# Key and query parts stored once and repeated by the loads, two buffers of parts, and the last projection between the first heads' scores

### What is the reference?

```python
x = x + attention(layernorm(x))            # x is (4, 512, 512) f32; 32 heads of 16
x = x + w_down @ (silu(w_gate @ y) * (w_up @ y))   # y = layernorm(x), inner size 1376

def attention(x):
    q, k, v = split(x @ w_attn + b_attn)
    scores = q @ k.T / 16 + slope[head] * (key_pos - query_pos)
    scores = where(key_pos <= query_pos, scores, -inf)
    return softmax(scores) @ v @ w_proj + b_proj
```

### What was edited?

`stack_k` and `stack_q` in DRAM hold three parts instead of six repeated blocks. The loads repeat a part by a stride of zero, with the 16 elements of a head outermost and the repeats inside, so that the rows of a part come in another order in `k_st` and `q_st`, the same in both. The parts have two buffers, the second laid over tiles that are used later (`quotients`, `x1`). `stack` is cut into `store` and `stack`, and `store(0)` stands ahead of weight chunks 4 and 5. The ten warm matmuls ahead of the last group's projection are gone, and that projection is issued six matmuls at a time between the scores of heads 0 to 3; the values' projection follows in eight heads instead of twelve. The mask's rows get a semaphore of their own.

```diff
@@ -103,8 +103,8 @@
 
 
 def kernel_body(nc, x_d, xo_d, w_d, bqk_d, bv_d, bp_d, mqk_d, mkq_d, ident_d, sel_d, qrows_d, krows_d, out_d):
-    stack_q = nc.dram_tensor("stack_q", [G, TERMS, P, OWN], BF16, kind="Internal").ap()
-    stack_k = nc.dram_tensor("stack_k", [G, TERMS, P, S], BF16, kind="Internal").ap()
+    stack_q = nc.dram_tensor("stack_q", [G, 3, P, OWN], BF16, kind="Internal").ap()
+    stack_k = nc.dram_tensor("stack_k", [G, 3, P, S], BF16, kind="Internal").ap()
     with ExitStack() as ctx:
         def sb(name, shape, dt=F32):
             return ctx.enter_context(nc.sbuf_tensor(name, shape, dt))
@@ -142,9 +142,15 @@
         sel_raw = pt[:, TT * D:TT * D + 4 * P].rearrange("p (q a m) -> p q a m", q=2, a=2)
         b_qk = sb("b_qk_sb", [P, 2 * G])
         b_v = sb("b_v_sb", [P, G])
-        q_part = sb("q_part", [P, 3, OWN], BF16)
+        quotients = sb("quotients", [P, 2 * OWN])
+        inverse, attn = quotients[:, 0:OWN], quotients[:, OWN:2 * OWN]
+        x1 = sb("x1", [P, QT, D])
+
+        q_part = [sb("q_part", [P, 3, OWN], BF16)[:, :, :],
+                  quotients[:, 0:3 * OWN // 2].bitcast(BF16).rearrange("p (i s) -> p i s", i=3)]
         warm = sb("warm", [P, S], BF16)
-        k_part = sb("k_part", [P, 3, S], BF16)
+        k_part = [sb("k_part", [P, 3, S], BF16)[:, :, :],
+                  x1[:, :, :].rearrange("p t d -> p (t d)")[:, 0:3 * S // 2].bitcast(BF16).rearrange("p (i s) -> p i s", i=3)]
         q_rest = sb("q_rest", [P, OWN])
         k_rest = sb("k_rest", [P, S])
         b_proj = k_rest
@@ -158,9 +164,6 @@
         mt = sb("mt", [2 * 4 * QT, 2, P], BF16)
         pv_hi = sb("pv_hi", [P, PV_RING, OWN], F32R)
         pv_lo = sb("pv_lo", [P, PV_RING, OWN], F32R)
-        inverse = sb("inverse", [P, OWN])
-        attn = sb("attn", [P, OWN])
-        x1 = sb("x1", [P, QT, D])
 
 
         x_in = [sem(f"x_in{t}") for t in range(TT)]
@@ -169,6 +172,7 @@
         bias_in = sem("bias_in")
         mask_in = sem("mask_in")
         rows_in = sem("rows_in")
+        steps_in = sem("steps_in")
         small_in = sem("small_in")
         xo_in = sem("xo_in")
         zeroed = sem("zeroed")
@@ -191,8 +195,8 @@
         part2_done = sem("part2_done")
         part3_dve = sem("part3_dve")
         part3_pool = sem("part3_pool")
-        q_stored = sem("q_stored")
-        k_stored = [sem(f"k_stored{i}") for i in range(3)]
+        q_stored = [sem(f"q_stored{u}") for u in range(2)]
+        k_stored = [[sem(f"k_stored{u}_{i}") for i in range(3)] for u in range(2)]
         stacked = [sem(f"stacked{g}") for g in range(G)]
         v_done = sem("v_done")
         v_copied = sem("v_copied")
@@ -243,15 +247,13 @@
             else:
                 eng.wait_ge(part3_pool, 2 * (g - THIRD_BY_DVE) + c + 1)
 
-        def third_part(eng, c, done):
-            part, rest = ((k_part, k_rest), (q_part, q_rest))[c]
+        def third_part(eng, g, c, done):
+            part, rest = ((k_part[g % 2], k_rest), (q_part[g % 2], q_rest))[c]
             eng.tensor_tensor(part[:, 2, :], rest[:, :], part[:, 1, :], ALU.subtract).then_inc(done, 1)
 
         def store_keys(eng, g, i):
 
-            r, m = K_ROWS[i]
-            eng.dma_start(stack_k[g, r:r + m].rearrange("r p s -> p r s"),
-                          k_part[:, i:i + 1, :].broadcast_to([P, m, S])).then_inc(k_stored[i], 16)
+            eng.dma_start(stack_k[g, i], k_part[g % 2][:, i, :]).then_inc(k_stored[g % 2][i], 16)
 
         def qk_bank(g, c):
 
@@ -316,26 +318,25 @@
                     chunk_split(sp, n - RAW)
                 sp.dma_start(w_raw[:, n % RAW, :], w_d[n]).then_inc(raw_in[n % RAW], 16)
 
-            def stack(g):
-
-                heads = slice(g * HG, (g + 1) * HG)
-
-                def load_keys(i):
-                    r, m = K_ROWS[i]
-                    sp.wait_ge(k_stored[i], (g + 1) * 16)
-                    sp.dma_start(k_st[r * HD:(r + m) * HD, heads, :],
-                                 stack_k[g, r:r + m].rearrange("r (e h) s -> (r e) h s", h=HG)).then_inc(stacked[g], 16)
-
+            def store(g):
                 third_parts_made(sp, g, 0)
                 store_keys(sp, g, 2)
                 third_parts_made(sp, g, 1)
+                sp.dma_start(stack_q[g].rearrange("r p s -> p r s"), q_part[g % 2]).then_inc(q_stored[g % 2], 16)
+
+            def stack(g):
+
+
+                heads = slice(g * HG, (g + 1) * HG)
+                for i, (r, m) in enumerate(K_ROWS):
+                    sp.wait_ge(k_stored[g % 2][i], (g // 2 + 1) * 16)
+                    sp.dma_start(k_st[r * HD:(r + m) * HD, heads, :],
+                                 stack_k[g, i].rearrange("(e a h) s -> e a (h s)", a=1, h=HG).broadcast_to([HD, m, HG * S])
+                                 ).then_inc(stacked[g], 16)
+                sp.wait_ge(q_stored[g % 2], (g // 2 + 1) * 16)
                 for r, m in K_ROWS:
-                    sp.dma_start(stack_q[g, r:r + m].rearrange("r p s -> p r s"), q_part[:, 0:m, :]).then_inc(q_stored, 16)
-                for i in range(len(K_ROWS)):
-                    load_keys(i)
-                sp.wait_ge(q_stored, (g + 1) * 48)
-                sp.dma_start(q_st[0:ROW_X, heads, :],
-                             stack_q[g].rearrange("r (e h) s -> (r e) h s", h=HG)).then_inc(stacked[g], 16)
+                    sp.dma_start(q_st[r * HD:(r + m) * HD, heads, :],
+                                 stack_q[g, 0:m].rearrange("r (e h) s -> e r (h s)", h=HG)).then_inc(stacked[g], 16)
 
             for t in range(TT):
                 sp.dma_start(x_tok[:, t, :], x_d[t]).then_inc(x_in[t], 16)
@@ -347,13 +348,17 @@
             load_chunk(2)
             load_chunk(3)
             sp.dma_start(mask_qk[:, :], mqk_d).then_inc(mask_in, 16)
+            store(0)
             load_chunk(4)
             load_chunk(5)
             stack(0)
+            store(1)
             load_chunk(6)
             stack(1)
+            store(2)
             load_chunk(7)
             stack(2)
+            store(3)
             load_chunk(8)
             stack(3)
             load_chunk(9)
@@ -388,14 +393,14 @@
             pool.dma_start(q_st[ROW_X:ROW_X + EXTRA, :, :], qrows_d).then_inc(rows_in, 16)
             for stack, at, n in ((k_st, 0, S), (q_st, S, OWN)):
                 pool.dma_start(stack[ROW_X + EXTRA:K_EXP, :, :], mkq_d[:, at:at + n].rearrange("r (a s) -> r a s", a=1).broadcast_to(
-                    [STEPS, H, n])).then_inc(rows_in, 16)
+                    [STEPS, H, n])).then_inc(steps_in, 16)
             pool.dma_start(ident_b[:, :], ident_d).then_inc(small_in, 16)
             pool.dma_start(sel_raw[:, :, :, :], sel_d).then_inc(small_in, 16)
 
             def third_parts(g):
                 for c in range(2):
                     pool.wait_ge(part2_done, 2 * g + c + 1)
-                    third_part(pool, c, part3_pool)
+                    third_part(pool, g, c, part3_pool)
 
             def low(n):
                 low_part(pool, n, w_lo_pool)
@@ -415,8 +420,8 @@
             zero = pool.to_reg(0.0)
             low(3)
             third_parts(2)
+            third_parts(3)
             low(6)
-            third_parts(3)
             low(7)
             for h in range(H):
                 select_keys(h)
@@ -439,13 +444,11 @@
 
             def parts(g):
 
-                for c, (part, rest) in enumerate(((k_part, k_rest), (q_part, q_rest))):
+                for c, (part, rest) in enumerate(((k_part[g % 2], k_rest), (q_part[g % 2], q_rest))):
                     act.wait_ge(qk_done, 2 * g + c + 1)
-                    if g and c == 0:
-                        for s in k_stored:
-                            act.wait_ge(s, g * 16)
-                    if g and c == 1:
-                        act.wait_ge(q_stored, g * 48)
+                    if g >= 2:
+                        for s in (k_stored[g % 2], q_stored[g % 2:g % 2 + 1])[c]:
+                            act.wait_ge(s, g // 2 * 16)
                     act.activation(part[:, 0, :], qk_bank(g, c)[:, 0:part.shape[2]], ACT.Identity,
                                    bias=b_qk[:, (1 - c) * G + g:(1 - c) * G + g + 1]).then_inc(part1_done, 1)
                     if c == 0:
@@ -500,19 +503,19 @@
             high(2)
             parts(0)
             high(3)
+            parts(1)
             high(4)
-            parts(1)
             high(5)
             parts(2)
+            parts(3)
             act.wait_ge(small_in, 32)
             act.copy(sel[:, :, :, :], sel_raw[:, :, :, :]).then_inc(sel_cast, 1)
             act.wait_ge(zeroed, 4)
             copy_values(0)
+            act.wait_ge(rows_in, 32)
+            place_maxima(0)
+            copy_values(1)
             high(6)
-            copy_values(1)
-            act.wait_ge(rows_in, 64)
-            place_maxima(0)
-            parts(3)
             copy_values(2)
             high(7)
             copy_values(3)
@@ -591,7 +594,7 @@
```

(40 more changed lines are left out.)

### Where does the old version spend its time?

The page is one execution under the profiler, slowest core; times in us unless marked ns, Lnnn a source line. Parts: engine busy times, 40 slices in busy tenths (PEclk is TensorE's granted clock), DMA queues, the critical chain, the costliest instruction groups (busy, mean ns, idle before and its releaser), DMA issues.

```text
span 174.0 us, 2927 instructions; the slowest of 8 cores (165.4 to 174.0 us)
## 1 busy us (share of the span) xinstructions
PE 154.2 (89%) x1069; PEld 111.4 (64%) x1069; DVE 103.4 (59%) x254; ACT 75.0 (43%) x120; POOL 68.1 (39%) x109
## 2 busy tenths in 40 slices
PE   7879999495989777968999999798999999999992
PEld 2358886373556444534555666374899999999981
DVE  1789302343699999996569786476772454451223
ACT  2086520430146286729346747122773464641110
POOL 1591050000036275366576999603065054510000
PEclk9999999995699999997599999999999999999999
DMA  6899997899797998998303031500046427000003
GB/s 151 238 290 236 124 281 207 174 273 273 181 319 182 183 308 227 185 352 331 126 1 125 1 112 50 193 14 0 0 135 225 147 102 240 5 0 0 0 0 121
DMA packets 15405, 26.58 MB, mean 153 GB/s; under 512 B 2619, under 2 KB 10331, under 8 KB 15003
## 3 DMA queue, kind: packets, MB, share of 16 engines
q1 hardware_dynamic: 10608, 22.62, 45.7%
q0 software_dynamic: 1840, 1.13, 5.2%
q10 hardware_dynamic: 2944, 2.66, 4.9%
HBM read 21.99 MB, written 5.24 MB: 157 GB/s over the span
## 4 chain that ended last, share of the span: by engine, by line
PE 44%; DMA 24%; POOL 12%; DVE 11%; SPq 3%; issue 2%; ACT 2%; ACTq 1%; DVEq 0%
PE bank L718 20%; PE st_ps L718 10%; DMA stack_q<-q_part 6%; DMA stack_k<-k_part 5%; POOL pt L411 5%; DMA q_st<-stack_q 5%; PE bank L798 5%; DMA w_raw<-weights 4%; POOL w_lo L303 4%; DMA pt<-x 3%; PE st_ps L779 3%; PE bank L840 2%; DVE w_lo L303 2%; PE st_ps L825 2%; DVE bank L604 2%
## 5 line engine op out<-in xcount | busy, mean ns | idle before, releaser
L303 POOL TENSOR_TENSOR w_lo<-w_raw,w_hi 128x1024 fp32r<-128x1024 f32 x14 | 34.2, 2442 | 28.4 <-ACT w_hi L438 28.4
L604 DVE CUSTOM_DVE_ANT_0 bank<-bank,mask_qk_sb 128x512 f32<-128x512 f32 x64 | 34.3, 577 | 11.4 <-PE bank L798 11.0
L477 ACT ACTIVATE pt<-st_ps 128x640 f32<-128x640 f32 x32 | 22.3, 705 | 14.8 <-PE st_ps L825 13.9
L438 ACT CAST w_hi<-w_raw 128x1024 fp32r<-128x1024 f32 x22 | 23.1, 1048 | 7.6 <-DMA w_raw<-weights 7.1
L798 PE MATMUL bank<-k_st,q_st 97*128 97x512 bf16 x64 | 18.7, 362 | 6.0 <-DVE mx L604 3.0
L411 POOL TENSOR_SCALAR_AFFINE_SELECT pt<-pt 128x128 f32<-128x128 f32 x64 | 18.9, 324 | 11.8 <-ACT pt L477 11.6
L303 DVE TENSOR_TENSOR w_lo<-w_raw,w_hi 128x1024 fp32r<-128x1024 f32 x11 | 14.5, 1328 | 9.2 <-ACT w_hi L438 9.2
L718 PE MATMUL st_ps<-xT,w_hi 128*128 128x256 f32 x96 | 18.2, 284 | 0.0
L825 PEld LDWEIGHTS st_ps<-q_st,k_st 113*128 113x128 bf16 x128 | 11.5, 101 | 9.5 <-issue 3.4
L825 PE MATMUL st_ps<-q_st,k_st 113*128 113x256 bf16 (+3 forms) x128 | 14.9, 243 | 2.4 <-ACT pt L477 1.9
L724 PE MATMUL st_ps<-warm 128*128 128x512 bf16 x55 | 14.9, 424 | 1.6 <-POOL v_all L382 1.3
(11 more groups left out here) (109 smaller groups left out, 260.1 us busy)
## 6 DMA issues: line engine op xcount, KB each, us to landing
w_raw<-weights SPq DMA_DIRECT2D x25, 512.0 KB, 6.2
stack_k<-k_part ACTq DMA_DIRECT2D x4, 384.0 KB, 9.8
k_st<-stack_k SPq DMA_DIRECT2D x4, 384.0 KB, 5.4
q_st<-stack_q SPq DMA_DIRECT2D x4, 384.0 KB, 7.1
pt<-x SPq DMA_DIRECT2D x4, 256.0 KB, 4.0
stack_k<-k_part ACTq DMA_DIRECT2D x4, 256.0 KB, 9.5
k_st<-stack_k SPq DMA_DIRECT2D x4, 256.0 KB, 5.4
stack_q<-q_part SPq DMA_DIRECT2D x4, 192.0 KB, 5.9
```

The source lines that it names most:

```text
L303: eng.tensor_tensor(w_lo[:, n % SLOTS, :], w_raw[:, n % RAW, :], w_hi[:, n % SLOTS, :].bitcast(F32), ALU.subtract).then_inc(done, 1)
L438: act.copy(w_hi[:, n % SLOTS, :], w_raw[:, n % RAW, :]).then_inc(w_hi_done, 1)
L477: act.activation(pt_h[h % PT_RING], st_ps[h % 2][:, 0:ST_W], ACT.Exp, scale=1.0 / HD).then_inc(exp_done, 1)
L604: dve.tensor_tensor_reduce(out, out, mask_qk[:, S - n:S], 1.0, NEG, ALU.add, ALU.max, mx[:, h % 4, t:t + 1]).then_inc(maxed, 1)
```

### How long did it take before?

| | |
|---|---|
| time, median of 3 runs | 174.62 us (173.46 to 174.8) |
| profiled execution: its time; span of its slowest core (core 5) | 175.76 us; 174.0 us |
| spans of the eight cores | 165.4 to 174.0 us |
| granted clock, core 5; the other cores | 0.961; 0.970 to 1.000 |
| busy on core 5: TensorE, VectorE, ScalarE, GpSimd | 154.2, 103.4, 75.0, 68.1 us |
| warm matmuls (L724), 55 | 14.9 us, mean 424 ns |
| DMA packets; bytes; under 2 KB | 15405; 26.58 MB; 10331 |
| HBM read; written | 21.99 MB; 5.24 MB |

### What was expected?

The DMA engines bound the kernel from 21 to 41.3 us (0.90 to 1.02 busy); 174.6 less 4.2 (3.2 weight wait, about 1.5 slow clock, less 0.5 later start) gave 170.4; predicted 170.3 us, range 165.5 to 174.6.

### Did it help?

Run time went up by 2.9%.

| | before | after |
|---|---|---|
| time, median of 4 runs each | 174.71 us | 179.48 us |
| ratio, 95% interval | | 1.0286 (1.0229 to 1.0343) |
| spans of the eight cores | 165.4 to 174.0 us | 173.4 to 177.7 us |
| granted clock of the cores | 0.961 to 1.000 | 0.932 to 0.951 |
| first score, mean of the cores | 40.2 us | 41.6 us |

The kernel became slower by 2.9%. Nearly all of it arises ahead of the first exponential: that comes 5.3 us later in the mean of the cores, and the way from there to the end is 0.7 us longer. Of the 5.3 us, 1.4 lie ahead of the first score (the first matmul of the scores) and 3.8 between it and the first exponential. The fast cores lost most: core 0 went from 165.9 to 175.6 us, core 6 from 165.4 to 173.4, while core 5, the slowest in both, went from 174.0 to 177.7 us.

What follows compares the result with a forecast made beforehand.

Steps and rivals of the forecast that it cites:

- That group 0 would land 5 us earlier: Before the first score: 1.2 MB less at 0.24 MB per us moves group 0's landing from 41.3 to about 36 us.
- That the moved work would only turn into idle TensorE: First score to first exponential: 22.2 us becomes 28 with the 5.8 us projection; first exponential at 64 instead of 63.4.
- 26.4 us: Ahead of the last projection: TensorE reaches it there, 33.0 less ten warm matmuls of 424 ns less 2.3 us idle.
- strongest way to the other side: Group 0's loads share DMA with weights 4 and 5, TensorE starts cold, end at 177 us; slower by over 1%: 0.14.
- That 4.7 us would be won later: After the first exponential: ScalarE's 3.2 us weight wait and about 1.5 us of slow clock go, less 0.5 for later start.
- 1.5 us of slow clock: TensorE after its idle stretch near the weight wait: clock of 0.76 for 14 us; about 1.5 us of this is won.

### Why was the prediction wrong?

The forecast was 170.3 us, faster by over 1%; the kernel took 179.48 us against 174.71.

**Main cause.** The change moves the last projection, 24 matmuls, and drops ten warm ones, from ahead of the first score to behind it. The first score waits for a round trip through DRAM (store the parts, load them in another order), and it came at 40.2 us before and 41.6 us after in the mean of the cores. Before, TensorE filled that wait and stood for at most 2.4 us of it; after, it is idle for 10.5 to 15.6 us, and the projection is added to the stretch behind, from the first score to the first exponential, which grew from 21.0 to 24.9 us. With TensorE's old order put back alone the time was that of the kernel before (ratio 1.003, 0.998 to 1.008); with the new order alone put into the kernel before it was 1.037 (1.031 to 1.043).

**That group 0 would land 5 us earlier: the step that failed first.** The prediction took the bytes ahead of the landing of the first eight heads' keys and queries (group 0), 1.2 MB less, and divided them by the mean rate, 0.24 MB per us; this moved the first score from 41.3 to 36 us. It came at 42.4 us on that core, 5. Both factors were off. The busy times of core 5 from 14 us to the landing, of the kernel before and then after:

```profile
14.00:41.13 27.13, 22.44 (x98) 17.67 (x96) 9.59 (x13) 8.48 (x12) 2.40 (x1) 0.97 1.03 227
14.00:42.25 28.25, 15.61 (x69) 12.96 (x67) 11.71 (x17) 11.14 (x17) 4.50 (x4) 0.80 1.22 199
```

These are 6.15 and 5.61 MB, so 0.54 MB less and not 1.2: with two buffers the next group's stores went out earlier, and the loads of its keys came ahead of the landing, issued from 35.2 us where it had been 42.1. And the rate was not constant. The first 14 us of this, before:

```profile
14.00:28.00 14.00, 14.00 (x63) 12.08 (x62) 6.01 (x8) 5.34 (x7) 2.40 (x1) 1.00 1.18 220
```

and after:

```profile
14.00:28.00 14.00, 14.00 (x63) 11.90 (x62) 8.46 (x13) 7.37 (x12) 3.47 (x3) 1.00 1.40 145
```

This stretch moved 1.05 MB less, most of it not by the halved stores but because weight chunks 4 and 5, issued at 11.7 and 15.3 us before, are now issued at 21.7 and 22.3 us, behind the first stores. As these bytes went away, the rate fell from 220 to 145 GB/s and the DMA share rose from 1.18 to 1.40, and the store of the query parts, half as large, took 10.5 us instead of 11.2. The time belonged to the 1.1 MB of mask, slope, identity and selection loads on GpSimd's queue, in packets of some 600 bytes: with four of these moved behind group 0, that store took 3.2 to 5.8 us on the eight cores instead of 7.5 to 11.3. The Trainium skill, DMA: Bandwidth & Descriptors, section Issuing engines are not separate DMA queues, says that transfers of ScalarE, SyncE and GpSimd run on the same 16 DMA engines and interleave whoever started them; the trace agrees, by that shorter store of SyncE's queue. The load behind the store had the two weight chunks beside it, which the change had put between stores and loads: with them behind the loads the last load took 4.7 to 6.9 us instead of 7.1 to 10.6, and the first score came 3.5 us earlier.

**That the moved work would only turn into idle TensorE.** This step was right in kind: the prediction charged 28 us for the stretch from first score to first exponential, the 22.2 us of core 5 and 5.8 of the projection (24 matmuls; the 25 of the prediction take in one of the first score). The stretch measured 25.5 us on core 5, 2.5 less than charged, so that 3.3 us were added and not 5.8. But it began at 42.4 instead of 36, and the first exponential came at 67.9 us and not at 64. The sum stood on the landing, and no margin was left when that did not come. Nor did the prediction ask what the moved work costs if nothing else is won: had the first score stayed at 41.3 us, its own 28 us gave 69.3 for the first exponential, where it had been 63.4. (The ten warm matmuls ahead of the projection took 2.35 us, not ten times their mean of 424 ns, so TensorE was free at 28.3 and not at 26.4 us; the sum does not use this.)

**The clock.** The prediction's strongest way to the other side named a landing at 39 us behind weights 4 and 5, a TensorE that starts cold after 12 us of idleness, and an end at 177 us. The late landing and the cold start both came, the landing later still, at 42.3 us on core 5, and the kernel took 179.48 us. But by itself neither is the main cause: with the old order put back the first score came as late, 41.3 us in the mean, and on seven of eight cores as cold, and the kernel took the time of the one before. After the change three scores took 1.23 us on all eight cores at the start, and 0.70 at full clock. The Trainium skill, TensorE: Matmul & The Clock Gate, section What's actually happening, has the throttled state as the default that activity releases; the granted clock of 0.50 in the idle stretch agrees. Filling the gap with 50 warm matmuls gave back 1.6 of the 3.8 us that the stretch behind the first score had grown, and brought the ratio from 1.0286 to 1.0215, with overlapping intervals: the clock is the smaller part.

**That 4.7 us would be won later: the second step that failed.** The prediction expected that ScalarE would no longer wait 3.2 us for weight chunk 9, and put 1.5 us of slow clock with it. The wait is gone, yet from the first exponential to the end it is 108.8 us in the mean where it was 108.1, and on core 5 it is 109.8 where it was 110.6. Three things stand against the gain. The wait was that of the slowest core: in the mean of the cores ScalarE had waited 1.3 us for weights there. VectorE's maxima of the 20 remaining heads have to be done behind the first exponential in any case, and VectorE had been busy for 9.26 of the 10 us around that wait (69 to 79 us). Its last maximum began 29.7 us after the first exponential on core 5 before and 28.9 us after the change, so 0.8 us was to be had; on core 6, where the wait had been 0.6 us, it was 25.3 and is 27.9 us. And the second set of maxima rows now met a full DMA (share 1.02 from 65 to 70 us) and landed late, so that TensorE waited 2.1 us for them on core 5 (0.6 before; start in us, duration in us, what):

```profile
67.25 6.95 DMA q_st<-mt
```

The low clock did not go away either. The prediction had it at 0.76 from 79 to 93 us; there it is full now, and low in the stretch before:

```profile
69.00:79.00 10.00, 6.92 (x52) 3.43 (x49) 7.17 (x29) 4.80 (x7) 2.95 (x12) 0.83 0.29 109
79.00:93.00 14.00, 12.63 (x153) 7.47 (x150) 13.03 (x51) 9.86 (x16) 10.59 (x25) 1.00 0.23 77
```

The step took a wait of an engine for time of the stage without asking which engine sets the stage's pace. That VectorE set it (busy for 13.03 of 14 us in the second row) is read from the traces; no run took its work away.

### What carries over to other kernels?

Before work is moved out of a stretch, ask what else is in it: work that fills a wait for a transfer is free there, and is paid for when it stands behind the wait (here 3.8 us, the clock included, for matmuls of 5.8 us). Before bytes are turned into time, see whose packets fill the engines; if another queue's short packets share them, halving one's own bytes may bring nothing. A transfer moved behind another wins at one wait and loses at the next where engines run their programs in order: list who needs it, and what stands behind them.

### What did the runs show of the hardware?

- Half the stored bytes (HBM written 5.24 to 2.88 MB, packets 15405 to 12333) did not shorten the round trip of group 0, and with TensorE's order put back the kernel's time was as before (ratio 1.003). The same change moved 1 MB of weights from ahead of the stores to ahead of the loads; no run halves the stores alone.
- In 14 to 33 us the same loads of GpSimd's queue account for 46.1% of the 16 engines' time before and 84.4% after, though their bytes are about the same (1.09 and 1.12 MB). From 14 to 28 us after the change its share is even 112.6%. So the share of such a table seems to count the waiting of its packets with it, and its growth is no sign of more work.
- A load of 256 KB (the selection matrix) took 22.1 us on GpSimd's queue when it was issued at 14.5 us (core 5), and 23.1 us when it was issued behind group 0, at 40.9 us (core 7). Early it held neither ScalarE nor TensorE; late it held TensorE for 13.06 us, until 25.3 us after the first score had started.
